# GpSimd work in two-block operations, and more of the scan's inputs made on GpSimd, in a fused Mamba and MoE kernel

## The edit

POOL's multiplication by C and its addition to y each take both blocks of a quarter in one operation of 1024 columns (C is broadcast over the blocks), except in the last quarter of phases 1 to 3, which stays with single blocks. The quarters in which POOL makes the second block of d_bu grow from six to nine in phases 1 and 2, and phase 3 gets nine, every third from the sixth on. Each such block is made right after POOL's work for the quarter two before it.

```diff
--- before.py
+++ after.py
@@ -55,7 +55,8 @@
     SH = 64
     AHEAD = range(19, 26)
     TAPPED = (10, 12, 14, 16)
-    SPLIT = (11, 12, 13, 15, 16, 17)
+    SPLIT = (6, 9, 11, 12, 13, 14, 15, 16, 17)
+    SPLIT_LAST = tuple(range(6, 4 * BODIES, 3))
     Z_SLOTS = (17, 18, 23, 24)
     AHEAD_FIRST = range(9, 26)
     LATE = PAIRS - SLOTS * (BODIES - 1)
@@ -181,11 +182,11 @@
 
         def is_split(p, i, c):
 
-            return 0 < p < CH - 1 and i * SLOTS + c in SPLIT
+            return p > 0 and i * SLOTS + c in (SPLIT if p < CH - 1 else SPLIT_LAST)
 
         def halves_made(p, quarter):
 
-            return (p - 1) * len(SPLIT) + sum(q <= quarter for q in SPLIT)
+            return (p - 1) * len(SPLIT) + sum(q <= quarter for q in (SPLIT if p < CH - 1 else SPLIT_LAST))
 
         def z_is_late(p):
 
@@ -517,20 +518,22 @@
                     pool.wait_ge(c_arrived[hf], (g + 1) * 16)
                 if p == 0:
                     pool.wait_ge(summed[r], g * 2 + hf + FREE)
-                for e in range(2):
-                    d = 2 * r + e
-                    pool.wait_ge(scan_done, g * 2 * SLOTS + 2 * c + e + 1 + 2 * FREE)
-                    nc.gpsimd.tensor_tensor(prod[:, r, e, :], states[:, hf, d, :], c_repl[:, hf, :],
-                                            ALU.mult).then_inc(prod_done[hf], 1)
-                    if d == DB - 1:
+                alone = p > 0 and i * SLOTS + c >= QUARTERS - 1
+                for d, blocks in ((2 * r, 1), (2 * r + 1, 1)) if alone else ((2 * r, 2),):
+                    e, end = d % 2, d + blocks
+                    pool.wait_ge(scan_done, g * 2 * SLOTS + 2 * (c - r) + end + 2 * FREE)
+                    nc.gpsimd.tensor_tensor(prod[:, r, e:e + blocks, :], states[:, hf, d:end, :],
+                                            c_repl[:, hf:hf + 1, :].to_broadcast([P, blocks, T]),
+                                            ALU.mult).then_inc(prod_done[hf], blocks)
+                    if end == DB:
 
                         nc.gpsimd.tensor_copy(carry[:, :, bass.ds(i * HALVES + hf, 1)],
                                               states[:, hf, :, T - 1:T]).then_inc(carry_saved[hf], 1)
                     if p > 0:
                         pool.wait_ge(y_started, p)
-                        pool.wait_ge(prod_done[hf], g * SLOTS + d + 1 + FREE)
-                        nc.gpsimd.tensor_tensor(y[:, d, :], y[:, d, :], prod[:, r, e, :],
-                                                ALU.add).then_inc(acc_done, 1)
+                        pool.wait_ge(prod_done[hf], g * SLOTS + end + FREE)
+                        nc.gpsimd.tensor_tensor(y[:, d:end, :], y[:, d:end, :], prod[:, r, e:e + blocks, :],
+                                                ALU.add).then_inc(acc_done, blocks)
 
             def finish(m):
 
@@ -612,11 +615,9 @@
                 for i in range(BODIES):
                     for c in range(SLOTS):
                         quarter(p, i, c)
-                        after = i * SLOTS + c
-                        if after in (10, 12, 14, 16):
-                            for q in (after + 1, after + 2):
-                                if is_split(p, 0, q):
-                                    second_block(p, q // SLOTS, q % SLOTS)
+                        q = i * SLOTS + c + 2
+                        if is_split(p, 0, q):
+                            second_block(p, q // SLOTS, q % SLOTS)
                         if p > 1 and i == 0 and c == 1:
                             finish(p - 2)
             finish(CH - 2)
```

## The computation

```python
# x: (1, 2048, 256); 512 inner channels, 16 states; 64 experts, top 8, and a shared one; all float32
h = layernorm(x) * (1 + ca) + sa
u, gate = split(h @ in_proj_w.T); u = silu(conv4(u) + conv_b)
dt_r, Bm, Cm = split(u @ x_proj_w.T); dt = softplus(dt_r @ dt_proj_w.T + dt_proj_b)
def step(state, xs):
    dA = exp(dt_t[:, :, None] * A[None])
    state = dA * state + (dt_t * u_t)[:, :, None] * B_t[:, None, :]
    y = einsum('bdn,bn->bd', state, C_t)
y = (scan(step) + u * D) * silu(gate)
x = x + ga * (y @ out_proj_w.T)
h = layernorm(x) * (1 + cb) + sb
x = x + gb * (moe(h) + shared_expert(h))
```

## Baseline

| what | before |
|---|---|
| time, median of 3 runs (lowest to highest) | 1006.25 us (1004.68 to 1006.49) |
| the profiled execution: its own time, its span | 1002.45 us, 1000.6 us |
| PE busy | 945.7 us (95%) |
| DVE busy | 810.7 us (81%) |
| POOL busy | 653.7 us (65%) |
| ACT busy | 390.2 us (39%) |
| POOL prod (line 523), 512 columns | x256, 330.8 us, mean 1298 ns |
| POOL add to y (line 532), 512 columns | x192, 247.2 us, mean 1287 ns |
| DVE scan (line 1073) | x240, 302.9 us, mean 1272 ns |
| DVE d_bu (line 1056), both shapes | x108, 122.7 us, mean 1136 ns |

### One profiled run, no edit

The page is one execution under the profiler, slowest core; times in us unless marked ns, Lnnn a source line. Parts: engine busy times, 40 slices in busy tenths (PEclk is TensorE's granted clock), DMA queues, the critical chain, the costliest instruction groups (busy, mean ns, idle before and its releaser), DMA issues.

```text
span 1000.6 us, 9620 instructions
## 1 busy us (share of the span) xinstructions
PE 945.7 (95%) x2418; PEld 429.0 (43%) x2418; DVE 810.7 (81%) x1138; ACT 390.2 (39%) x635; POOL 653.7 (65%) x574
## 2 busy tenths in 40 slices
PE   7978978989999999899999999899999999999997
PEld 3433324434434446344344455344444554444443
DVE  6689998999999879999999979999999553434343
ACT  3556554444445343544444444344444030110111
POOL 2689897799988873999988856999999200000000
PEclk8899999899999999999999999999999999999998
DMA  5222122354535452444445452455555324444441
GB/s 196 69 61 85 63 80 72 115 165 141 147 124 167 150 173 80 147 148 147 143 142 156 140 163 79 148 181 159 187 173 159 116 68 142 124 127 121 128 131 53
DMA packets 84363, 129.31 MB, mean 129 GB/s; under 512 B 11724, under 2 KB 32844, under 8 KB 84180
## 3 DMA queue, kind: packets, MB, share of 16 engines
q1 hardware_dynamic: 84000, 128.15, 41.6%
q10 hardware_dynamic: 308, 0.54, 0.2%
HBM read 125.75 MB, written 2.90 MB: 129 GB/s over the span
## 4 chain that ended last, share of the span: by engine, by line
PE 47%; DVE 2%; issue 1%; ACT 1%; ACTq 0%; DVEq 0%
PE bank L1469 14%; PE bank L1447 14%; PE bank L1458 14%; PE bank L1509 1%; PE bank L1418 1%; DVE states L1073 1%; PE bank L1343 1%; PE bank L1442 1%; PE bank L1494 0%; PE bank L1528 0%; PE bank L1378 0%; PE bank L1425 0%; DVE inter L1100 0%; DVE act L1081 0%; DVE bank L1090 0%
## 5 line engine op out<-in xcount | busy, mean ns | idle before, releaser
L523 POOL TENSOR_TENSOR prod<-states,c_repl 128x512 f32<-128x512 f32 x256 | 330.8, 1298 | 78.1 <-DVE states L1073 75.6
L1073 DVE TENSOR_TENSOR_SCAN states<-bank,carry,d_bu 128x512 f32<-128x512 f32 x240 | 302.9, 1272 | 8.0 <-ACT bank L734 5.2
L734 ACT ACTIVATE bank<-dt,a_neg 128x512 f32<-128x512 f32 x256 | 175.8, 690 | 248.4 <-DVE states L1073 248.3
L532 POOL TENSOR_TENSOR y<-y,prod 128x512 f32<-128x512 f32 x192 | 247.2, 1287 | 21.5 <-POOL prod L523 0.4
L1458 PE MATMUL bank<-h_moe,w_gu 128*128 128x512 f32 x512 | 242.9, 597 | 13.0 <-DVE bank L1090 13.0
L1469 PE MATMUL bank<-inter,w_down 128*128 128x512 f32 (+1 forms) x528 | 248.3, 593 | 1.4 <-DVE inter L1100 1.4
L1447 PE MATMUL bank<-h_moe,w_gu 128*128 128x512 f32 x512 | 244.0, 599 | 4.8 <-DVE inter L1100 4.7
L750 ACT ACTIVATE act<-bank 128x512 f32<-128x512 f32 x132 | 78.3, 594 | 252.3 <-PE bank L1447 226.0
L1458 PEld LDWEIGHTS bank<-h_moe,w_gu 128*128 128x128 f32 x512 | 96.4, 190 | 139.6 <-issue 115.8
L1469 PEld LDWEIGHTS bank<-inter,w_down 128*128 128x128 f32 (+1 forms) x528 | 99.7, 190 | 123.6 <-issue 123.2
L1447 PEld LDWEIGHTS bank<-h_moe,w_gu 128*128 128x128 f32 x512 | 94.4, 190 | 132.8 <-issue 132.3
(11 more groups left out here) (149 smaller groups left out, 598.9 us busy)
## 6 DMA issues: line engine op xcount, KB each, us to landing
w_gu<-pair_w SPq DMA_DIRECT2D x132, 256.0 KB, 2.7
w_rep<-w_scratch SPq DMA_DIRECT2D x264, 128.0 KB, 3.2
w_down<-pair_w SPq DMA_DIRECT2D x132, 128.0 KB, 2.6
c_repl<-bc_scratch SPq DMA_DIRECT2D x64, 256.0 KB, 3.8
b_rep<-bc_scratch SPq DMA_DIRECT2D x63, 256.0 KB, 3.7
x_tok<-x_in SPq DMA_DIRECT2D x4, 512.0 KB, 3.7
out_dram<-x_mid SPq DMA_DIRECT2D x4, 512.0 KB, 2.8
w_in<-in_proj SPq DMA_DIRECT2D x1, 1024.0 KB, 6.1
```

What stands on the lines that cost most here:

```text
L523: nc.gpsimd.tensor_tensor(prod[:, r, e, :], states[:, hf, d, :], c_repl[:, hf, :], ALU.mult).then_inc(prod_done[hf], 1)
L532: nc.gpsimd.tensor_tensor(y[:, d, :], y[:, d, :], prod[:, r, e, :], ALU.add).then_inc(acc_done, 1)
L734: nc.scalar.activation(da_bank(p, i, c, e)[:], dt[p % 2][:, d, :], ACT.Exp, scale=a_neg[:, d, bass.ds(i * HALVES + c // 2, 1)]).then_inc(d ...
L1073: v.tensor_tensor_scan(states[:, hf, d, :], da_bank(p, i, c, e)[:], d_input[:, e, :], carry[:, d, bass.ds(i * HALVES + hf, 1)], ALU.mult, ...
```

## Forecast, written ahead of the run

Three engines (DVE, PE, POOL) were taken as nearly full together in phases 1 to 3. Gains of 1.7 (phase 3) + 2.2 (phases 1 and 2) - 0.5 (phase 0) = 3.4 us gave 1002.9 us, range 999.8 to 1006.6.

## Timing with the edit

New time over old: 1.0025, so close to no change.

The changed kernel took 1006.18 us (median of 20 runs, 1002.41 to 1010.97), the kernel before 1003.72 us in the 20 runs that stood beside it (1001.82 to 1006.49). The ratio is 1.0025, 95% interval [1.0015, 1.0035]: slower by a quarter of a per cent, about 2.5 us. The profiled execution has a span of 1003.5 us and took 1005.38 us.

A forecast was written before the change was run, and what follows sets the result against it.

The forecast's parts named there:

- the term that was mis-sized: Phase 0: each product reaches PE about 1.1 us later, most of it hidden; 0.5 us taken off.
- The gain: Added halves of d_bu on POOL free DVE: 1.7 us in phase 3, 2.2 us in phases 1 and 2.
- its floor: Phase 3: PE's twelve matmuls a quarter need 5.16 us, so at most 0.11 us a quarter is let through.
- a second limit: Phase 3: POOL needs about 5.2 us a quarter, stays close to full and lets through about 0.05 us.
- The way to slower that was named: POOL starts after both scans, falls behind: 2 us in phase 0, 1 us in each later phase, 1009 us.
- Its other half: From phase 1 on: states and C rows come late to DVE, 1 us in each later phase.

## Looking back

### Why the prediction was wrong

The prediction was 1002.9 us, 3.4 us faster; measured was a ratio of 1.0025 [1.0015, 1.0035], some 2.5 us slower, which had been given a chance of 0.13. The measured 1006.18 us lies inside the range of 999.8 to 1006.6 us, but that is luck: the range was counted from 1006.25 us, the median of three runs of the kernel before, which takes 1003.72 us in twenty. The way was wrong. The cause is two costs of longer GpSimd operations, one sized far too small and one left out, about 4 us each, which together outweigh a gain of 5 to 6 us.

- **Phase 0: the term that was mis-sized.** The prediction said that each product reaches PE 1.1 us later, that most of this is hidden, and took off 0.5 us. The delay of one product was right. But phase 0's engines are one loop through lists of fixed order: GpSimd's product, PE's sum, behind it PE's transposes and projections, behind those ScalarE's copies, and behind these the B row and the exponentials that VectorE needs. Four times in 120 us the delay came through, 3.5 us in all, as the profiles of the changed kernel with and without two-block products in phase 0 show. With phase 0 alone put back to single blocks the kernel went from 1.0025 to 0.9979 of the time before, and two-block products in phase 0 alone, on the kernel before, cost 0.43%, about 4.3 us.
- **The seams, the first two quarters of phases 1 to 3: the term that was missing.** The sum took the durations of VectorE's operations as fixed. But some of them, when they meet a running GpSimd operation, wait until it ends, and GpSimd's operations had grown from 1.27 to 2.36 us. At the start of phases 1 to 3 VectorE runs the short operations of the expert router and of the norm, whose delay isn't made up afterwards: neg_max went from 0.17 to 1.16 us, the comparison with the logits from 0.83 to 1.97 us, and var_eps, which opens the norm's inverse root, grew by 0.6 us in phase 1 and by 1.05 us in phases 2 and 3. Six quarters of GpSimd work (two in each phase) put back to single operations took the kernel from 1.0025 to 0.9979 of the time before, as much as all of phase 0, and with both put back it took 0.9940. With only the second quarter of each phase in pairs again it took 0.9963: neg_max and the comparison grew back, var_eps did not.
- **The gain: right in kind, too small.** It was put at 3.9 us before the 0.5 us were taken off: 1.7 us in phase 3 and 2.2 us in phases 1 and 2. With both costs undone the kernel took 998.2 us against 1003.3 us before, 5.1 us less by the medians and 6.0 us by the ratio. In its profile phase 3, from gating to gating, lasts 194.2 us against 197.5 us, 3.3 us less, and phases 1 and 2 give 3.1 us. The terms behind it hold: half a d_bu saves 0.54 us on VectorE (1.20 to 0.66), GpSimd's pair takes 4.84 us where 4.8 was estimated, and TensorE's quarter fell from 5.27 to 5.15 us, its floor. What was wrong is that GpSimd's own 5.2 us were taken as a second limit that would let through 0.05 us a quarter only. GpSimd does need 5.25 us (two quarters of 4.84 and one of 6.07), but it may fall behind: in the changed kernel the end of its work for a quarter goes from 5.0 us behind the scans to 8.3 us over the phase, and TensorE came down to its floor all the same.
- **What brings the gain.** The added halves do. Without them, the kernel with two-block operations in the middle of phases 1 to 3 alone took 1.0010 [0.9999, 1.0020] of the time before. Whether the halves need the room that the two-block operations make on GpSimd wasn't tried.
- **The way to slower that was named** had the late sums of phase 0 in it, at 2 us, with a total of 1009 us; the cost of phase 0 is twice its 2 us. Its other half, 1 us a phase for states and C rows that come late from phase 1 on, isn't what the trace shows: GpSimd does fall behind in phase 3, but TensorE keeps its 5.15 us a quarter, and the loss is in held operations.
- **Left open.** The four z_gate operations a phase in phases 1 and 2, also held (from 0.81 to 1.43 us on average), add 5 us of VectorE time in the changed kernel; no kernel undid that alone. In the profile VectorE falls 1.5 us further behind at each pair of them and has it back within a few quarters, where it used to wait for ScalarE, so most of it seems hidden.

### What to carry to other kernels

Making operations longer to save their fixed cost saved 0.2 us an operation here, and by itself no time, not even in phase 3, where GpSimd was busy for 96 of 100 us. It costs wherever another engine waits for the first part of the result, or has to wait for the end of an operation to get at a shared resource. Before merging, look for short operations of the other engine whose duration varies between equal instances, and keep short operations beside chains without slack; here 3 phases times 2 quarters of them were worth 4 us. In a stage whose engines wait for each other in fixed order, idle time doesn't show that a delay of 1 us is hidden: TensorE was idle for 16 of 100 us of phase 0 in the kernel before (60 to 160 us), and the delay still came through to VectorE four times.

### What the runs showed of the hardware

- A VectorE operation of four columns (neg_max, all in SBUF) that meets a running GpSimd operation lasts until that one ends: 0.17 us alone, 1.23 us beside a 1024-column product. Not every operation is: each MATCH_REPLACE8 of 64 columns took 0.20 us, also beside the 1024-column addition to y. Operations with one input in PSUM weren't held: the scan kept its mean (1272 ns before, 1274 ns after) beside the same GpSimd operations, and z_gate from tmp_c and a PSUM bank stays at 0.68 us, while z_gate from tmp_c and z_gate, both in SBUF, goes to 1.41 to 1.46 us and ends 0.55 us after the product beside it (8 of 8).
- The hold works in the other direction too: a GpSimd product of 2.36 us lasted 3.19 us when it started while VectorE made d_bu from two SBUF operands.
- On GpSimd 512 columns take 1.27 us and 1024 columns 2.36 us, so the fixed part is 1.27 times 2 less 2.36, 0.18 us; a sum that waits for the product just before it starts 0.17 us after its end.
